# Second FFN of a gated two-layer block: ScalarE order, one-element scales, GpSimd order, and an earlier start of the first tiles

## The diff under test

In the steady loop: ScalarE does Silu 1 of a tile ahead of quantising the previous tile's h, where it came behind; the [128 x 2] operations of `x_scales` become pairs of [128 x 1] ones (the reciprocal stays), and the product of the scales with `ath` becomes a tensor_scalar with `ath` as the scalar; GpSimd does `x_gain` ahead of `x_norm`. At the seam: statistics, maxima and scales of x for tiles 0 and 1 are done about a batch earlier in the last attention batches; `attn_end` is split into `attn_take` and `attn_add`; the latent mean of the last batch goes ahead of `up(0)`, which then runs in one piece; the Silu table is asked for by a dummy activation. At the end: h of tile 14 is turned by TensorE as that of tile 15 is, where it went through HBM.

```diff
--- before.py
+++ after.py
@@ -469,7 +469,8 @@
             for t in range(1, NT):
                 if t >= 3:
                     store(t - 3)
-                h_turned(t - 1, (t - 1) % 2, (t - 1) // 2 or None)
+                if t < NT - 1:
+                    h_turned(t - 1, (t - 1) % 2, (t - 1) // 2 or None)
                 if t + 2 < NT:
                     x_turned(t + 2, t % 2, t // 2 + 1)
             store(NT - 3)
@@ -602,7 +603,7 @@
             attn_norm(0)
             attn_norm(1)
 
-            with po.loop(NB - 2, 2) as b:
+            with po.loop(NB - 3, 2) as b:
                 attn_norm(b + 2)
                 latent_norm(b)
 
@@ -623,6 +624,8 @@
                 pool.tensor_scalar(xc, x_res[:, t, :], -1.0, mv[:, 0, 0:1], ALU.mult, ALU.add).then_inc(S["xc_ready"], 1)
 
             def x_gain(t):
+                if not isinstance(t, int) or t >= 1:
+                    pool.wait_ge(S["qi_ready"], t)
                 pool.wait_ge(S["xc_ready"], t + 1)
                 pool.tensor_tensor(xg[:, :, :], xc.unsqueeze(1).to_broadcast([P, 2, L]), g12[:, :, :],
                                    ALU.mult).then_inc(S["xg_ready"], 1)
@@ -644,22 +647,24 @@
             def ffn_body(t, s, nxt2):
                 h_rms(t - 1)
                 if nxt2:
+                    x_gain(t + 2)
                     x_norm(t + 2)
-                    x_gain(t + 2)
                 for c in range(4):
                     h_gain(t, s, c)
 
+            attn_norm(NB - 1)
             pool.wait_ge(S["gs_in"], 48)
             x_norm(0)
             x_centre(0)
             x_gain(0)
-            latent_norm(NB - 2)
+            latent_norm(NB - 3)
             x_norm(1)
             x_centre(1)
             x_gain(1)
-            x_norm(2)
+            latent_norm(NB - 2)
             x_gain(2)
             latent_norm(NB - 1)
+            x_norm(2)
             for c in range(4):
                 h_gain(0, 0, c)
             ffn_body(1, 1, True)
@@ -957,6 +962,8 @@
                 for k in range(4):
                     act.wait_ge(S["pt_tr"], 4 * b + k + 1)
                     act.activation(probT[:, k, :], ps[:, 3 + k, :], ACT.Copy).then_inc(S["pt_out"], 1)
+                if isinstance(b, int) and b == NB - 2:
+                    x_quant(0)
                 if widen is not None:
                     values_widen(widen)
                 if nxt:
@@ -976,10 +983,11 @@
             exps(0, 0)
             attn_body(0, 0, True, False)
             act.wait_ge(S["bw_in"], 16 * 12)
-            with act.Fori(0, NB // 2 - 1) as i:
+            with act.Fori(0, NB // 2 - 2) as i:
                 for u in range(2):
                     attn_body(2 * i + 1 + u, (1 + u) % 2, True, True, 4 * i + 2 * u)
-            x_quant(0)
+            attn_body(NB - 3, 1, True, True, 8)
+            attn_body(NB - 2, 0, True, True, 10)
             attn_body(NB - 1, 1, False, True)
 
 
@@ -1006,10 +1014,10 @@
                     act.wait_ge(S["hq_stored"], 16 * t)
                 act.activation(hqb, hqi, ACT.Copy).then_inc(S["hqb_ready"], 2)
 
-            def h_out():
+            def h_out(t):
                 for n in range(2):
-                    act.wait_ge(S["hT_tr"], n + 1)
-                    act.activation(hqT[:, 1, 8 * n:8 * n + 8, :].rearrange("p f n -> p (f n)"), bank_bf(n),
+                    act.wait_ge(S["hT_tr"], 2 * (t + 2 - NT) + n + 1)
+                    act.activation(hqT[:, t % 2, 8 * n:8 * n + 8, :].rearrange("p f n -> p (f n)"), bank_bf(n),
                                    ACT.Copy).then_inc(S["hT_out"], 1)
 
             def h_squares(t, s, n):
@@ -1021,24 +1029,28 @@
                                accum_out=q4[:, 16 + n:17 + n]).then_inc(S["sq_done"], 1)
 
             def ffn_body(t, s, nxt2, prev):
-                if nxt2:
+                if nxt2 and prev:
                     x_centre(t + 2)
                 silu(t, s, 0)
+                if not prev:
+                    relu(NB - 1)
+                silu(t, s, 1)
                 if prev:
                     h_quant(t - 1, 1 - s % 2)
-                silu(t, s, 1)
-                if not prev:
-                    relu(NB - 1)
                 silu(t, s, 2)
                 if prev:
                     h_widen(t - 1)
+                else:
+                    x_quant(t + 2)
                 silu(t, s, 3)
                 h_squares(t, s % 2, 0)
-                if nxt2:
+                if nxt2 and prev:
                     x_quant(t + 2)
                 h_squares(t, s % 2, 1)
 
             x_quant(1)
+            x_centre(2)
+            act.activation(junk[:, 0:1], eps_ln[:, 0:1], ACT.Silu)
             ffn_body(0, 0, True, False)
             ffn_body(1, 1, True, True)
             with act.Fori(0, 3) as i:
@@ -1046,8 +1058,9 @@
                     ffn_body(4 * i + 2 + u, (2 + u) % 4, True, True)
             ffn_body(NT - 2, 2, False, True)
             ffn_body(NT - 1, 3, False, True)
+            h_out(NT - 2)
             h_quant(NT - 1, 1)
-            h_out()
+            h_out(NT - 1)
 
 
         @block.tensor
@@ -1337,6 +1350,8 @@
             def hidden_T(t):
                 for n in range(2):
                     pe.wait_ge(S["hqb_ready"], 2 * t + n + 1)
+                    if n == 0 and t == NT - 2:
+                        pe.wait_ge(S["h_done"], 4 * NT + 1)
                     for f in range(8):
                         last = pe.transpose(bank_bf(n)[:, f * P:(f + 1) * P], hqb[:, (8 * n + f) * P:(8 * n + f + 1) * P],
                                             identb[:, :])
@@ -1357,14 +1372,12 @@
                 pe.wait_ge(hT_in[s], 16 * pair)
                 down(t - 2, s, 0, FT)
 
-            pe.wait_ge(S["bw_ready"], 12)
-            pe.wait_ge(xT_in[0], 16)
-            up(0, 0, (0, 1))
             pe.wait_ge(S["nvar_ready"], NB - 1)
             pe.wait_ge(S["gx_out"], NB)
             latent_mean(NB - 1)
-            up(0, 0, (2, 3))
-            pe.wait_ge(S["x3_done"], 4 + 2 * NB)
+            pe.wait_ge(S["bw_ready"], 12)
+            pe.wait_ge(xT_in[0], 16)
+            up(0, 0, range(4))
             out_proj(NB - 1, NB)
             pe.wait_ge(xT_in[1], 16)
             up(1, 1, range(4))
@@ -1373,13 +1386,11 @@
             with pe.Fori(0, NT // 2 - 2) as i:
                 for u in range(2):
                     ffn_body(2 * i + 4 + u, u, i + 2)
-            pe.wait_ge(hT_in[0], 16 * (NT // 2))
-            down(NT - 2, 0, 0, FT)
-            hidden_T(NT - 1)
-            pe.wait_ge(S["hT_out"], 1)
-            down(NT - 1, 1, 0, 8)
-            pe.wait_ge(S["hT_out"], 2)
-            down(NT - 1, 1, 8, FT)
+            for t in (NT - 2, NT - 1):
+                hidden_T(t)
+                for n in range(2):
+                    pe.wait_ge(S["hT_out"], 2 * (t + 2 - NT) + n + 1)
+                    down(t, t % 2, 8 * n, 8 * n + 8)
 
 
         @block.vector
@@ -1743,23 +1754,29 @@
                 v.scalar_tensor_tensor(out=hln[1], in0=hln[0], scalar=sm[:, 6:7], in1=beta,
                                        op0=ALU.mult, op1=ALU.add).then_inc(S["ln_ready"], 1)
 
-            def attn_end(b):
+            def attn_take(b):
                 for o in range(2):
                     row = ds(2 * b + o, 1)
                     v.wait_ge(S["wt_done"], 2 * b + o + 1)
                     dv.done(v.scalar_tensor_tensor(out=tmp3[:, o, :], in0=ps[:, o, :], scalar=cols3[:, 2 + o:3 + o],
                                                    in1=ctx3[:, row, :].rearrange("p a t -> p (a t)"),
                                                    op0=ALU.add, op1=ALU.add))
+
+            def attn_add(b):
                 dv.wait()
                 for o in range(2):
                     xr = x_res[:, ds(2 * b + o, 1), :].rearrange("p a t -> p (a t)")
                     v.scalar_tensor_tensor(out=xr, in0=tmp3[:, o, :], scalar=tg[:, 1:2], in1=xr,
                                            op0=ALU.mult, op1=ALU.add).then_inc(S["x3_done"], 1)
 
+            def attn_end(b):
+                attn_take(b)
+                attn_add(b)
 
             def x_stats(t):
                 if not isinstance(t, int) or t >= 1:
                     v.wait_ge(S["xg_ready"], t)
+                    v.wait_ge(S["r4_ready"], t)
                 dv.done(v.bn_stats(bn[:, 0, :], x_res[:, ds(t, 1), :].rearrange("p a l -> p (a l)")))
                 dv.wait()
                 settle()
@@ -1772,12 +1789,16 @@
             def x_scales(t, s):
                 v.wait_ge(S["r4_ready"], t + 1)
                 dv.wait()
-                dv.done(v.tensor_scalar(q4[:, 7:9], q4[:, 5:7], q4[:, 4:5], CLIP_MIN, ALU.mult, ALU.max))
+                for j in range(2):
+                    dv.done(v.tensor_scalar(q4[:, 7 + j:8 + j], q4[:, 5 + j:6 + j], q4[:, 4:5], CLIP_MIN, ALU.mult, ALU.max))
                 dv.wait()
                 dv.done(v.reciprocal(q4[:, 5:7], q4[:, 7:9]))
```

(67 more changed lines are left out.)

## The program it belongs to

```python
def _L1_ffn_ref(x, w1, g1, w2, g2, w3, g3):
    def _rmsnorm(x, g):
        return g * (x * lax.rsqrt(mean(x * x, axis=-1, keepdims=True) + EPS))
    def _act_quant(x):
        scale = 127.0 / clip(max(abs(x), axis=-1, keepdims=True), 0.0001, None)
        return clip(round(x * scale), -128, 127) / scale
    def _ternary_quant(w):
        s = mean(abs(w))
        return round(tanh(w / (s + EPS))) * arctanh(s)
    def _linear_bit(x, w, g):
        return einsum('bsd,od->bso', _act_quant(_rmsnorm(x, g)), _ternary_quant(w))
    h = silu(_linear_bit(x, w1, g1)) * _linear_bit(x, w2, g2)   # 512 -> 2048, twice
    return _linear_bit(h, w3, g3)                               # 2048 -> 512
...
x = x + tanh(g_xattn[1]) * _L1_xattn_ref(_layernorm(x), ctx_2048, ...)
x = x + tanh(g_ffn[1]) * _L1_ffn_ref(_layernorm(x), ...)
```

## Where the time went without the edit

| | before |
|---|---|
| median of three runs | 732.02 us |
| profiled execution, its own time | 736.98 us |
| span of the profile | 735.2 us |
| granted TensorE clock, mean | 0.956 |
| busy TensorE / VectorE / ScalarE / GpSimd over the span | 86% / 77% / 66% / 49% |
| the same in 600 to 620 us, of 20 us | 18.01 / 17.20 / 17.24 / 16.14 us |
| first matmul of `up(0)`, `up(2)`, `up(15)` | 519.23, 547.63, 705.65 us |
| 16 matmuls of the last `down` | 3.63 us |
| four small operations of `x_scales(1)` at 516.09 us, GpSimd idle | 0.23, 0.17, 0.14, 0.23 us |

### Profiler output for the unedited kernel

The page is one execution under the profiler, slowest core; times in us unless marked ns, Lnnn a source line. Parts: engine busy times, 40 slices in busy tenths (PEclk is TensorE's granted clock), DMA queues, the critical chain, the costliest instruction groups (busy, mean ns, idle before and its releaser), DMA issues. The chain is left out here.

```text
span 735.2 us, 9463 instructions
## 1 busy us (share of the span) xinstructions
PE 629.7 (86%) x2814; PEld 368.8 (50%) x2843; DVE 562.9 (77%) x1020; ACT 485.9 (66%) x726; POOL 359.2 (49%) x438
## 2 busy tenths in 40 slices
PE   2799999979991598989989999996878787878895
PEld 1777777757781344534446555563324343433342
DVE  5556788857859389956885888886888888888862
ACT  2836675656555498997525567565468788888882
POOL 2457888869845462200000010123478777777750
PEclk9999999999996599989999999998889999999998
DMA  7948789999910053057199000001135555455542
GB/s 286 366 129 263 237 306 270 301 289 343 322 59 0 36 220 108 36 194 265 31 203 247 11 0 0 0 0 29 29 75 146 149 148 157 143 150 150 150 150 71
DMA packets 125698, 111.52 MB, mean 152 GB/s; under 512 B 85264, under 2 KB 92192, under 8 KB 124512
## 3 DMA queue, kind: packets, MB, share of 16 engines
q1 hardware_dynamic: 119088, 98.46, 44.7%
q10 hardware_dynamic: 6576, 12.67, 5.2%
HBM read 61.75 MB, written 28.92 MB: 123 GB/s over the span
## 5 line engine op out<-in xcount | busy, mean ns | idle before, releaser
L1101 PE MATMUL ps<-arena 128*128 128x288 f32 x640 | 161.3, 413 | 9.1 <-DVE turn L1492 3.8
L1101 PEld LDWEIGHTS ps<-arena 128*128 128x128 f32 x640 | 122.7, 193 | 44.8 <-issue 5.6
L1333 PE MATMUL ps<-arena 128*128 128x512 bf16 x509 | 115.5, 385 | 26.8 <-DVE arena L1840 26.7
L633 POOL TENSOR_TENSOR arena<-arena 128x512 f32<-128x512 f32 x64 | 81.4, 1282 | 45.0 <-DVE arena L1840 44.9
L1333 PEld LDWEIGHTS ps<-arena 128*128 128x128 bf16 x512 | 49.6, 99 | 93.5 <-DVE arena L1840 29.7
L538 POOL TENSOR_TENSOR arena<-arena 128x1024 f32<-128x1024 f32 x32 | 60.6, 1894 | 15.9 <-PE ps L1101 9.7
L1349 PE MATMUL ps<-arena 128*128 128x512 bf16 x242 | 58.9, 388 | 6.5 <-DMA arena<-hq_d 5.1
L1482 DVE TENSOR_TENSOR turn<-ps,arena 128x768 f32<-128x768 f32 x32 | 30.6, 957 | 43.1 <-PE ps L1101 31.2
L1207 PE MATMUL ps<-arena 128*128 128x512 bf16 x251 | 57.9, 391 | 3.9 <-DVE arena L1640 2.7
L1171 PE MATMUL ps<-arena 128*128 128x512 bf16 (+1 forms) x249 | 57.6, 387 | 2.8 <-ACT arena L861 2.2
L1000 ACT ACTIVATE arena<-arena,q 128x1024 int16<-128x1024 f32 x32 | 35.0, 1141 | 31.6 <-DVE q L1860 31.6
(11 more groups left out here) (210 smaller groups left out, 1335.0 us busy)
## 6 DMA issues: line engine op xcount, KB each, us to landing
arena<-in_L_ffn_w SPq DMA_DIRECT2D x48, 512.0 KB, 5.5
arena<-kpad_d ACTq DMA_DIRECT2D x16, 512.0 KB, 6.2
hq_d<-arena SPq DMA_DIRECT2D x15, 512.0 KB, 2.6
tern_d<-late SPq DMA_DIRECT2D x24, 256.0 KB, 5.5
arena<-in_x SPq DMA_DIRECT2D x4, 1024.0 KB, 9.5
arena<-in_ctx SPq DMA_DIRECT2D x4, 1024.0 KB, 17.3
arena<-in_L_ffn_w ACTq DMA_DIRECT2D x8, 512.0 KB, 5.0
x_d<-arena SPq DMA_DIRECT2D x4, 1024.0 KB, 4.2
```

The costliest lines, as they stand in the source:

```text
L633: pool.tensor_tensor(hg[:, s, sl], hh[:, s, sl], g3[:, sl], ALU.mult).then_inc(S["hg_done"], 1)
L1101: last = pe.matmul(ps[:, 4 * s + lo, 0:NB * PAIRS], toep[:, u, (LB - 1 - lo + li) * P:(LB - lo + li) * P], kv[:, s, li, :], start=(li == 0 ...
L1333: last = pe.matmul(ps[:, bank, :], xq4T[:, s, 4 * j + k, :], w[:, k, c * L:(c + 1) * L], start=(k == 0), stop=(k == LB - 1))
```

## Measured

The edit saved 4.6% of the run time.

The changed kernel takes 700.05 us (median of 4 runs, 695.1 to 703.42) against 733.64 us of the kernel before beside it: ratio 0.954, 95% interval 0.947 to 0.961. The profiled execution took 698.72 us with a span of 696.9 us, where the one of before took 736.98 us with 735.2 us.

The account below looks back on a forecast made before the run. No engine is full in the steady loop; a chain closes it at 12.40 us a tile. 732 - 15 (loop) - 5 (end) - 5 (seam) = 707 us, likeliest 706; 8 times in 10 between 697 and 718.

Parts of the forecast that it names:

- The wait of VectorE's small scales on GpSimd: Steady loop: two x_scales operations (0.80 and 1.11 us) wait for GpSimd's h_gain products; one-element ones should not, worth about 1.2 us.
- The chain: Steady loop: gate 3 to the next gate 3 through GpSimd and VectorE, falling to near 10.4 us, below TensorE's 10.7.
- The allowance for a collision: Steady loop: x_widen may wait for x_gain in some tiles, so 11.1 us a tile is taken, 15 us over twelve tiles.
- The two reorderings: Steady loop: x_gain ahead of x_norm starts x_max about 0.8 us sooner; Silu 1 moved forward keeps gate 1 from waiting.
- The seam: At up(1) and up(2), held by VectorE: same work packed without waits, TensorE may keep its clock; about 5 us.
- The end: Tile 14 loses the HBM trip: 5.08 us wait and some 1.9 us of slow matmuls go, about 5 us net.
- fewer collisions: Likeliest case of the whole forecast: 706 us instead of the summed 707.

## Afterwards

### Why the prediction was right, and where its terms were off

The main cause of the gain is the second FFN's steady loop: a tile of 128 rows went from 12.40 to 10.36 us, 20.8 of the 35.2 us that the traces show for the changed part of the kernel. (`up` is a tile's first 32 matmuls and `down` its last 16; VectorE's gates 0 to 3 combine the four chunks of `up` with their Silus, and the next tile's `up` waits for gate 3.) With all three edits of the loop undone and the rest of the change kept, the tile took 12.40 us again and the kernel 721.63 us, against 700.05.

- **The wait of VectorE's small scales on GpSimd was read rightly and is the largest single part.** The prediction took 0.80 and 1.11 us of two [128x2] operations, against 0.23 and 0.14 with GpSimd idle, as waiting for GpSimd's products, and put the edit at about 1.2 us a tile. With only this edit in the loop a tile took 11.24 us, 1.16 less. The one-element operations took 0.31 to 0.33 us a pair amid GpSimd's products and 0.32 to 0.33 with GpSimd idle. That VectorE and GpSimd share something was argued from one pair of durations; the timeline of the changed kernel with the [128x2] scales put back adds that the second one ends with GpSimd's product (613.93 and 613.92 us, and 627.13 and 627.11 a tile later). The Trainium skill, SBUF — State Buffer, section "Who interferes with whom", says that VectorE and GpSimd share one pair of ports under an exclusive lock, taken by a tensor_scalar or cast in a two-port mode, and that an operation of VectorE with two SBUF inputs contends with GpSimd's reads as well. The traces agree: 0.80 us for the tensor_scalar, 1.11 for the tensor_tensor, 2.47 for the cast. The Trainium skill, VectorE: DVE Perf Modes, section "Mode 2×_2P", says that this mode splits the data along the outermost dimension that isn't one. That a [128x1] operation has nothing to split is an inference from it; the 0.33 us a pair agree. One element alone is not what helps. A [128x1] scalar_tensor_tensor of the attention, which has two tensors as inputs, took 1.72 us behind the moved x_gain ahead of `up(0)`, where it had taken 0.21, while a [128x1] copy just ahead of it took 0.15; in the traces of the six variants of the changed kernel it took 1.59 to 1.72. The form counts too: the product with `ath` had to become a tensor_scalar.
- **The chain was named rightly, its floor a little too high.** The prediction said that a chain closes the loop, from gate 3 through GpSimd's products for h and x (h_gain, x_gain), VectorE's maxima of x (x_max), the scales and the statistics back to gate 3, and that it would fall to about 10.4 us, below TensorE's own 10.7. TensorE's own work is 10.36 us: 6.91 from the start of `up` to that of `down` (569.18 to 576.09) and 3.45 to the next `up`. The 10.7 came from adding the durations of the two groups, 7.08 and 3.6, whose ends overlap the next start. TensorE is busy 136.5 of 137.2 us from `up(2)` to `up(15)`, so in the steady tiles nothing on the other engines can shorten it further. Only the first of these tiles is longer: its `up(2)` took 9.61 us at the lower clock (granted clock 0.50 from 535.56 to 540 us), 2.5 more than the others.
- **The allowance for a collision was the term that missed.** The prediction feared that VectorE's x_widen, a cast, would wait for x_gain where that now starts, took 11.1 us a tile for it, and so 15 us for the loop instead of 20.8 (12.40 less 11.1 over twelve tiles is 15.6; the 1.25 a tile that it used is a slip). In the changed kernel x_widen took 0.42 us in every tile of the loop after the first, since it starts 0.13 to 1.05 us ahead of x_gain. But the fear had the right object. With the [128x2] scales put back, x_widen started 0.17 us behind x_gain, took 2.47 us in nearly every tile, and the tile took 13.19 us, worse than with all three edits undone. With x_gain made to wait for x_widen in that kernel it took 0.42 us again, the tile 12.16 and the kernel 716.39 us instead of 730.21. What decides is which of the two starts first: in the changed kernel's tile at 602.53 us the cast was only 0.13 us ahead and still took 0.42 us, while x_gain took 2.51 instead of 2.36. GpSimd starts x_gain behind the norm of h, whose second addition waits for ScalarE's last squares; in the changed kernel ScalarE's work ends later behind gate 3, which holds x_gain back just enough (GpSimd idles 0.66 us there).
- **The two reorderings were put in the right place, but they are worth something only together.** With the one-element scales, x_gain ahead of x_norm without Silu 1 ahead gave 10.97 us a tile against 11.24, Silu 1 ahead without it gave nothing (11.24), and both gave 10.36. Gate 1 needs both x_max, which stands ahead of it on VectorE, and Silu 1; moving only the one that comes last helps just until the other is last. Without Silu 1 ahead, ScalarE's last squares are later too, and hold x_gain back 0.3 us more (GpSimd idles 0.96 us for them against 0.66).
- **The seam gave 9.0 us, not 5.** The prediction saw the waits of `up(1)` and `up(2)` (4.4 us came between `up(0)` and `up(2)`) and left out the stretch ahead of `up(0)`, where x of tiles 0 and 1 was prepared between the last attention batches' own steps: 4.6 us came there. Of the 4.4 us, 2.8 belong to the three edits of the loop, which act on these tiles too: with them undone the stretch took 26.75 us instead of 23.97 (28.40 before). So the seam by itself gave 6.2. The work wasn't packed without waits, as the prediction had it: TensorE still idled 0.93 and 2.16 us ahead of the last two pieces of `up(1)` and 4.70 us ahead of `up(2)`, and 1.40 us ahead of `up(0)` for the scalar_tensor_tensor of the first point. The larger part is the clock, which the prediction named only as a possibility. The same 144 TensorE instructions ahead of `up(2)` took 41.34 us of busy time before and take 35.50: 5.8 of the 9.0 us. Eight float32 matmuls of the last batch took 6.73 us with 3.54 us of idle time before them; now they take 3.70 us after 1.41 us idle. The granted clock was 0.76 in the last 14.2 us ahead of `up(0)` and is 1.00 in the last 11.6. It was not kept to the end: `up(2)`, 7.07 us before, now gives 2.5 us back. The parts of the seam were not tried one by one, so how much each move gave is open.
- **The end gave 5.4 us where 5 were expected.** Tile 14's h no longer goes through HBM: `down(14)` lost 4.4 us of waiting (5.08 to 0.67) and 1.9 us of slow matmuls (5.50 to 3.63), and ScalarE's copies and the earlier place of the work took back the rest. Seam and end together, with the loop of before, made the kernel 1.7% faster (ratio 0.983, 0.977 to 0.990).

The prediction was 706 us, the measured time is 700.05. Its terms took off 25 us (and one more for fewer collisions), the stages of the traces 35.2: the loop 5.8 us more than forecast, the seam 4.0, the end 0.4, all on the same side. That the totals are only 6 us apart is partly chance: the medians differ by 33.6 us and not by 35.2, and the kernel before took 733.64 us beside the changed one, 1.6 more than the 732 from which the sum started.

### What to carry to other kernels

A VectorE operation of a few elements that takes microseconds beside a busy GpSimd is waiting for it; written as one-element tensor_scalar operations it took 0.33 us a pair and didn't wait, while a one-element operation with two tensor inputs still did (1.72 us instead of 0.21). Ask of each longer VectorE copy or cast which GpSimd instruction starts just before it: order edits can't be judged alone, as here the same two reorderings cost 0.8 us a tile with one form of a tiny operation and gave 0.9 with the other. Read an engine's own work per round from start to start of its groups; adding their durations overstates it, here by 0.3 us.

### What the runs showed of the hardware

- VectorE's cast of 128x1024 int16 takes 0.42 us when it starts ahead of GpSimd's product, even by 0.13 us, and 2.47 us when it starts 0.17 us behind a 2.35 us product of GpSimd: it ends 0.29 us behind the product.
- GpSimd seems to wait in turn: a [128x1] operation of it that starts 0.10 us behind that cast took 0.36 us in the loop of before, where its neighbours take 0.19; its 2.36 us product took 2.51 where it started 0.13 us behind the cast.
- VectorE's [128x1] scalar_tensor_tensor on two tensors took 1.72 us when it started 0.64 us behind that product and ended 0.02 us behind it; it took 0.21 us in every attention batch of the kernel before.
- Where GpSimd's products run back to back (three in 3.74 us), a [128x2] tensor_scalar took 1.31 us and ended at 605.17, a third of the run before its end at 606.38, and the tensor_tensor behind it took 1.11: VectorE gets in at the end of one product, not at the end of the run of them.
- TensorE fell to its lower level (1.2 GHz of 2.4) in the seam behind idle times of 3.5 to 4.7 us: in the changed kernel `up(2)` takes 9.61 us after 4.70 us of idle time, at a granted clock of 0.50 in its first 4.4 us, and `up` takes 7.07 us in the tiles behind it.
